# Graph attention on one core: blocks of 128 ranked nodes in full-array matmuls, against blocks of 64 in four 64x64 tiles

## The chip, the cores and the metric

The kernel runs on 1 core of one Trainium2 chip. The metric is the device time in microseconds (us) of one execution, lower is better. It is timed as the median of several executions.

## The reference

N = 2048 nodes with 128 features; `adj` is 2048x2048, `W` 128x128, `a` 1x256, all float32. Cut to what matters:

```
h     = relu(layernorm(x));  XW = h @ W
s_col = XW @ a[:128];        s_row = XW @ a[128:]
den   = exp(leaky_relu(s_row[:,None] + s_col[None,:], 0.01))   # 2048 x 2048
num   = adj @ den
att   = where(num != 0, den / num, 0)
out   = x + adj @ (att @ XW)
```

## The kernel before

`den` is never built from 2048x2048 exponentials. After factors of row and column are taken out, an entry is the larger of two products, so with the columns sorted by `s_col` each row of `den` changes its kind at one place. The kernel ranks the nodes by their column score (VectorE comparisons, counted partly by TensorE), cuts the ranked columns into 16 blocks of 128 (T = 16), and sends each of the 2048 rows to the one block in which it changes its kind. Only in this block does it need a real weight row. For all other blocks its share is one of two constants: a "carry" row, one pair for each block.

**Before the main loop** (the first 78 us): `adj` is loaded by rows, transposed on TensorE (L386), copied by ScalarE (L656) into `big`, and stored as `adj_t` in DRAM in two halves h = 0, 1 of 1024 columns i. The rank gives the index tables (VectorE L890 to L989). `carries(0)` on TensorE (L511, 128x32 tiles, four beside each other) makes the carry rows, which ScalarE copies (L716) and stores (L719). `w_sorted` (the sorted column weights) comes out of a matmul with one-hot matrices (L525), the slot tables out of `pick` (L530). `XW` goes to `xw_dram` and is later gathered in sorted order (L344) and scaled by `w_sorted` on ScalarE (L746).

**Main loop**, STEPS = 64, in two passes (h = 0 and h = 1) of S = 32 slots. A slot holds R = 126 gathered rows and 2 carry rows, all of one block. For each step g:

- GpSimd gathers the slot's 128 rows of 1024 floats from `adj_t` (L359), up to eight steps ahead; rows that a slot does not use are left out of the transfer;
- ScalarE makes the 128x128 weights `den_now` (`den`, L741), five steps ahead; the block is read from a table with `value_load`;
- TensorE (`slots`, L558) multiplies: two matmuls of 128x512, into one pair of the PSUM bank pairs;
- VectorE (`add`, L999) adds the 128x1024 result to the block's place in `big`.

A block may be complete only when the slot at which its last row can lie is added (`last_slot`, 16 slots in). Then ScalarE squares it, takes Ln and Exp (`inverse`, L755 to L759: 1/num^2), VectorE multiplies twice (`scale` L1010, `att` L1018), and TensorE adds the product with `XW` to the sums in PSUM (`product`, L571, two matmuls of 128x512). In pass 0 a block is taken every second step from step 16 to 46 (`scale_step(e)` = 2e + 16), in pass 1 one each step. `product` comes LAG = 5 steps behind. The eight 1 MB pieces of `adj_t` of half 1 are stored during pass 0 (piece k waits for step 2k), and `carries(1)` (L511) goes between its steps, two tiles a step from step 6.

**After it**: the final product `adj @ sums` (`final`, L591) has 64 matmuls of 128x512 over `adj_t` that is reloaded into `big`; the first half (32 of them) needs the sums of pass 0 and stands between the last five products, and the second half (32) stands behind the turned and scaled sums of pass 1 (L765, L580, L1025). Then four results are copied (L806), turned (L602), added to x (L1056) and stored.

Every engine works its own list in program order; semaphores order them. Float32 matmuls appear in the profile as two instructions each.

Of the kernel before, what the change touches and what calls it, by code (L numbers as in the profile page):

```python
# [13 lines left out]
ALU = mybir.AluOpType  # L14
# [20 lines left out]
def build_gnn(nc, x, adj, w, a, out):  # L35
# [10 lines left out]
    R = P - 2  # L46

    S = (N + R * T) // R
    assert S == 2 * T
# [13 lines left out]
    STEPS = 2 * S  # L63
    BLOCKS = 2 * T

    Q = H // 4
    LAG = 5
    XW_LEAD = 9
# [3 lines left out]
    H1_TURN = {0: T - 2, 1: T - 1}  # L72
    W_BC_AT = {2: (2, 4), 3: (3, 5)}
    ROWS_AT = {4: ((0, 7), (1, 4)), 5: ((2, 5), (3, 7))}
    ROW_EXP_AT = 6
    H1_CARRIES = {6 + k: (2 * k, 2 * k + 1) for k in range(T // 2)}
    H1_CARRIES_AT = 14

    def last_slot(e):
        return e // T * S + T + e % T  # L80

    def scale_step(e):
        return 2 * e + T if e < T else S + e

    def att_step(e):
        return scale_step(e) + 2

    def product_step(e):
        return scale_step(e) + LAG
# [5 lines left out]
    with ExitStack() as ctx:  # L95
# [6 lines left out]
        adj_t = [nc.dram_tensor(f"adj_t{h}", (N + 2 * T, H), F32, kind="Internal").ap() for h in range(2)]  # L102
        adj_t_rows = [v[0:N, :].rearrange("(t p) i -> p t i", p=P) for v in adj_t]
        xw_dram = nc.dram_tensor("xw_dram", (N, FO), F32, kind="Internal").ap()
# [15 lines left out]

        x_sb = reg_w[:, :].rearrange("p (t f) -> p t f", f=P)
        lo_square = reg_w[:, 0:N // 2].bitcast(BF16).rearrange("p (t r) -> p t r", r=P)
        node_in = reg_w[:, CH:CH + T * T].bitcast(BF16).rearrange("p (k t n) -> p k t n", t=T, n=T)
        lo_hot = reg_w[:, N // 2:N].bitcast(BF16).rearrange("p (t r) -> p t r", r=P)
        pick_step = reg_sq[:, 0:3 * T * S].rearrange("p (t n) -> p t n", n=3 * S)
# [5 lines left out]
        squares = [reg_sq[:, k * H:(k + 1) * H] for k in range(2)]  # L131
        scaled = [reg_n[:, k * H:(k + 1) * H] for k in range(2)]
# [3 lines left out]
        def temp(*shape):  # L136
            n = 1
            for d in shape:
                n *= d
            at = used[0]  # L140
            used[0] += n
            assert used[0] <= N
            v = reg_n[:, at:at + n]
            if len(shape) == 2:
                v = v.rearrange("p (a b) -> p a b", b=shape[1])
            return v
# [5 lines left out]
        iota_step = sb("iota_step", [P, S])  # L152
        iota_tile = sb("iota_tile", [P, T])
        iota_one = sb("iota_one", [P, T])
        node = sb("node", [P, T])
        node_skip = sb("node_skip", [P, T])
        prow = sb("prow", [P, 1])
        row_flag = sb("row_flag", [P, 4])
# [5 lines left out]
        neg_gp = sb("neg_gp", [P, T])  # L164
        w_nat = sb("w_nat", [P, T])
        w_rest = sb("w_rest", [P, T])
        w_split = sb("w_split", [P, WSORT, T], BF16)
        slot_gp = sb("slot_gp", [P, S])
        slot_np = sb("slot_np", [P, S])
        w_sorted = sb("w_sorted", [P, T])  # L170
        w_inv = sb("w_inv", [P, T])
        node_sorted = sb("node_sorted", [P, T], U32)
# [3 lines left out]
        counts = sb("counts", [P, 2, T])  # L176
        rank = sb("rank", [P, T])
        minus_lo = sb("minus_lo", [P, T])
        slot_idx = sb("slot_idx", [P, S], U32)
        block_of = sb("block_of", [P, S])  # L180
        block_int = sb("block_int", [P, S], I32)
        goes_on = sb("goes_on", [P, S])
# [3 lines left out]
        bound_in = temp(T)  # L186
        member_ext = temp(T, T + 1)
        member = temp(T, T // 2).rearrange("p a b -> p (a b)").bitcast(BF16).rearrange("p (a b) -> p a b", b=T)
        carry_w = temp(T, 2 * T)
        hit = temp(T, T)  # L190
        minus_s = temp(T)
        hi = temp(T)
        wide = temp(S, T)
        in_step = den_now[:, 0:4, :].rearrange("p a b -> p (a b)").rearrange("p (a b) -> p a b", b=S)
# [6 lines left out]
        sort_in = reg_sq[:, 3 * N // 4:3 * N // 4 + WSORT * T * T // 2].bitcast(BF16).rearrange(  # L201
# [877 lines left out]
```

## Time and profile before

| | us |
|---|---|
| median of 3 runs (346.46 to 350.33) | 347.01 |
| profiled execution, its own time | 346.12 |
| its span, first to last instruction | 344.4 |
| main loop starts (first slot) | 78.0 |
| last add of the main loop has ended, about | 266 |
| products of pass 1 have ended | 308.0 |

The span is what the rows below are read against; 1.7 us of the execution's time lie outside it. Mean granted TensorE clock: 0.978 of full speed.

### The profile page before, as it was taken

To read this page: it belongs to the slowest core of one execution; us is meant where nothing else is said; L and a number is where in the kernel's file an instruction comes from. 1 tells how busy PE (TensorE), PEld (TensorE's weight loads), DVE (VectorE), ACT (ScalarE), POOL (GpSimd) and SP (SyncE) were. 2 spreads that over 40 slices of the span, in tenths; PEclk is the share of its full clock that TensorE was granted. 3 is DMA by queue.
4 is the path that set the end of the run, shared out by engine and by line. 5 is a ranking of instruction groups with operands and counts; after the bars stand their busy time and mean duration, and the time that the engine had idled before them with its cause. 6 is when DMAs were issued, how large, how long until landed. Compare 5 with 4: busy or idle time off the path is not lost.

```text
span 344.4 us, 4769 instructions
## 1 busy us (share of the span) xinstructions
PE 316.4 (92%) x1532; PEld 168.2 (49%) x1532; DVE 217.3 (63%) x318; ACT 193.2 (56%) x297; POOL 96.6 (28%) x107
## 2 busy tenths in 40 slices
PE   8998987749999997899999999999899699999995
PEld 4998975645663332344444444334333244444442
DVE  5879969811444448899898898999999800000001
ACT  1669977043454217998877873999998700010000
POOL 2001004032675457566544453541000000000000
PEclk9999999886999999999999999999999899999998
DMA  8999999974899971258998733204736211121012
GB/s 273 420 314 386 372 416 417 416 260 173 305 412 415 403 263 32 72 149 298 311 322 269 236 117 132 69 2 155 273 123 220 88 61 61 63 71 50 10 50 61
DMA packets 28333, 73.53 MB, mean 213 GB/s; under 512 B 6547, under 2 KB 13077, under 8 KB 26261
## 3 DMA queue, kind: packets, MB, share of 16 engines
q1 hardware_dynamic: 16132, 53.55, 41.4%
q0 software_dynamic: 9728, 18.37, 15.9%
q10 hardware_dynamic: 2448, 1.31, 1.4%
q8 instruction: 12, 0.20, 0.2%
q14 instruction: 13, 0.10, 0.1%
HBM read 70.32 MB, written 19.14 MB: 260 GB/s over the span
## 4 chain that ended last, share of the span: by engine, by line
PE 77%; DMA 7%; DVE 6%; issue 4%; ACT 3%; ACTq 1%; DVEq 1%; POOLq 0%
PE ps L558 28%; PE ps L591 17%; PE ps L571 14%; PE ps L386 6%; PE ps L511 4%; PE ps L458 3%; DMA ring<-in_adj 2%; DVE big L999 2%; DMA adj_t<-den_now 2%; DMA adj_t<-reg_sq 1%; ACTq L719 1%; DMA ring<-adj_t,slot_idx 1%; PE ps L404 1%; PE ps L451 1%; PE ps L397 1%
## 5 line engine op out<-in xcount | busy, mean ns | idle before, releaser
L558 PE MATMUL ps<-ring,den_now 128*128 128x512 f32 x256 | 122.6, 610 | 10.7 <-DMA ring<-adj_t,slot_idx 5.3
L999 DVE SCALAR_TENSOR_TENSOR big<-big,goes_on,ps 128x1024 f32 x64 | 81.8, 1277 | 43.6 <-PE ps L558 43.3
L359 POOL DMA_INDIRECT ring<-adj_t,slot_idx x64 | 70.9, 1108 | 80.8 <-PE ps L558 51.7
L558 PEld LDWEIGHTS ps<-ring,den_now 128*128 128x128 f32 x256 | 45.6, 192 | 75.0 <-issue 70.5
L591 PE MATMUL ps<-big,row_bc 128*128 128x512 f32 x128 | 58.0, 609 | 5.0 <-issue 3.7
L571 PE MATMUL ps<-big,table 128*128 128x512 f32 x128 | 60.0, 593 | 0.0
L755 ACT ACTIVATE reg_sq<-big 128x1024 f32<-128x1024 f32 x32 | 33.7, 1052 | 16.5 <-DVE big L1018 11.1
L741 ACT ACTIVATE den_now<-reg_w,slot_np,slot_gp 128x128 f32 x64 | 30.7, 484 | 21.0 <-PE ps L558 11.5
L591 PEld LDWEIGHTS ps<-big,row_bc 128*128 128x128 f32 x128 | 24.6, 195 | 35.8 <-issue 34.3
L1010 DVE SCALAR_TENSOR_TENSOR reg_n<-row_bc,w_inv,big 128x1024 f32<-128x1024 f32 x32 | 41.0, 1282 | 1.5
L1018 DVE TENSOR_TENSOR big<-reg_n,reg_sq 128x1024 f32<-128x1024 f32 x32 | 39.0, 1218 | 2.2 <-ACT reg_sq L759 2.2
L656 ACT COPY big<-ps 128x512 f32<-128x512 f32 x64 | 32.5, 624 | 13.8 <-PE ps L386 13.7
L571 PEld LDWEIGHTS ps<-big,table 128*128 128x128 f32 x128 | 24.4, 190 | 30.5 <-issue 30.3
L757 ACT ACTIVATE reg_sq<-reg_sq,eps_col 128x1024 f32<-128x1024 f32 x32 | 36.7, 1148 | 1.0
L759 ACT ACTIVATE reg_sq<-reg_sq 128x1024 f32<-128x1024 f32 x32 | 33.8, 1057 | 1.0
L386 PE MATMUL ps<-ident,ring 128*128 128x128 f32 x256 | 31.8, 279 | 2.4 <-ACT big L656 1.3
L386 PEld LDWEIGHTS ps<-ident,ring 128*128 128x128 f32 x256 | 28.9, 144 | 4.6 <-issue 3.1
L1025 DVE TENSOR_TENSOR row_bc<-ps,p_nat 128x1024 f32<-128x1024 f32 x2 | 2.4, 1220 | 33.6 <-PE ps L580 33.6
L1056 DVE TENSOR_TENSOR ring<-ps,ring 128x512 f32<-128x512 f32 x4 | 2.8, 692 | 28.0 <-PE ps L602 28.0
L765 ACT COPY ring<-ps 128x512 f32<-128x512 f32 x2 | 1.2, 585 | 33.0 <-PE ps L571 33.0
L344 POOL DMA_INDIRECT table<-xw_dram,node_sorted x16 | 18.0, 1122 | 4.9 <-issue 2.7
L806 ACT COPY ring<-ps 128x512 f32<-128x512 f32 x4 | 2.3, 585 | 28.9 <-PE ps L591 28.9
(177 smaller groups left out, 210.8 us busy)
## 6 DMA issues: line engine op xcount, KB each, us to landing
ring<-in_adj SPq DMA_DIRECT2D x16, 1024.0 KB, 7.9
adj_t<-big SPq DMA_DIRECT2D x16, 1024.0 KB, 16.9
big<-adj_t SPq DMA_DIRECT2D x32, 512.0 KB, 4.0
reg_w<-in_x SPq DMA_DIRECT2D x2, 512.0 KB, 4.5
xw_dram<-table ACTq DMA_DIRECT2D x1, 1024.0 KB, 8.2
ring<-adj_t,slot_idx POOLq DMA_INDIRECT x64, 5.5
out<-ring SPq DMA_DIRECT2D x4, 256.0 KB, 2.3
table<-xw_dram,node_sorted POOLq DMA_INDIRECT x16, 4.8
```

The costliest lines, as they stand in the source:

```text
L359: nc.gpsimd.indirect_dma_start(out=half_slots[k], out_offset=None, in_=adj_t[h], in_offset=bass.IndirectOffsetOnAxis(ap=slot_idx[:, s:s + ...
L386: last = nc.tensor.transpose(ps[:, C + g, k * P:(k + 1) * P], ring[:, r % RING, t * P:(t + 1) * P], ident[:])
L558: nc.tensor.matmul(ps[:, b + c, :], den_now[:, k, :], half_slots[k][:, c * CH:(c + 1) * CH], start=True, stop=True).then_inc(num_done, 1)
L571: nc.tensor.matmul(ps[:, C + h * HC + c, :], table[:, J, 0:FO], half_of(h, J, c * CH, CH), start=(J == 0), stop=(J == T - 1), skip_group_c ...
L591: last = nc.tensor.matmul(ps[:, c, :], att_sum[:, t, :], half_of(c // HC, t, c % HC * CH, CH), start=(t == 0), stop=(t == T - 1))
L656: nc.scalar.copy(big[:, g * G:(g + 1) * G, r * P:(r + 1) * P], ps[:, C + g, :].rearrange("p (k i) -> p k i", k=G)).then_inc(adj_sb, 1)
L755: nc.scalar.activation(sq, half_of(h, J), ACT.Square).then_inc(squared, 1)
L757: nc.scalar.activation(sq, sq, ACT.Ln, bias=eps_col[:, 1:2]).then_inc(logged, 1)
L759: nc.scalar.activation(sq, sq, ACT.Exp, scale=-1.0).then_inc(recip_ok, 1)
L999: V.scalar_tensor_tensor(out=part, in0=part, scalar=goes_on[:, s:s + 1], in1=ps[:, b:b + HC, :].rearrange("p b n -> p (b n)"), op0=ALU.mul ...
L1010: V.scalar_tensor_tensor(out=scaled[e % 2], in0=row_bc[:, h * H:(h + 1) * H], scalar=w_inv[:, J:J + 1], in1=half_of(h, J), op0=ALU.max, op ...
L1018: V.tensor_tensor(half_of(h, J), scaled[e % 2], squares[e % 2], ALU.mult).then_inc(att_ok, 1)
```

## The change

Blocks have 64 nodes (B = 64, NB = 32), a half slot has 62 rows and 2 carry rows, and a pass has HS = 65 half slots in PAIRS = 33 steps of two (STEPS = 66). A step still gathers 128 rows of 1024. Its two half slots lie in partitions 0 to 63 and 64 to 127, and each is multiplied by its own 64x64 weights for each half of the 1024 columns: four matmuls in four 64x64 tiles instead of two on the full array. The results of one half slot fill one bank (partitions: column half times block row; 512 elements), so an add, a Square, an Ln, an Exp and the two multiplications each become 512 elements wide and twice as many. `product` has its two matmuls in the two 64-row tiles. `inverse`, `scale`, `att` and `product` of a block follow as soon as its last half slot can be added: in both passes the blocks lie in steps 16 to 32 of the pass, two a step. XW is scaled by the unsorted weights on ScalarE before the main loop and scattered by rank (16 indirect DMAs, 12 of them before the loop), then loaded in order. Carries have two tiles 64 columns wide of 512 elements each instead of four of 32 columns and 256 elements. `carries(1)` stands in steps 12 to 27. The final product's first half (32 units) is taken one unit a step from step 39. The 15th row block of `adj` is turned before the loop. Index tables for blocks are twice as wide, and the adds need a second table for the second half slot. The core of the diff:

```diff
-    R = P - 2
-    S = (N + R * T) // R
+    B = P // 2
+    NB = N // B
+    R = B - 2
+    HS = NB + N // R
+    PAIRS = (HS + 1) // 2
-    def scale_step(e):
-        return 2 * e + T if e < T else S + e
-    def product_step(e):
-        return scale_step(e) + LAG
+    H1_CARRIES = {12 + k: (k,) for k in range(T)}
+    SCATTERED_EARLY = 12
+    FINAL_FROM = 39
+    FINAL_UNITS = 1
+    def last_half(e):
+        return e // NB * HS + min(e % NB + HS - NB, HS - 1)
+    def inverse_at(e):
+        return e // NB * PAIRS + max((e % NB + HS - NB) // 2, PAIRS // 2)
+    def scale_at(e):
+        return inverse_at(e) + 1
+    def product_at(e):
+        return inverse_at(e) + 3
...
+            pool.wait_ge(rank_int_ok, 1)
+            pool.wait_ge(xw_scaled, T)
+            for t in range(2):
+                scatter(t)
             pool.wait_ge(hit_ok, 1)
...
+            for t in range(2, SCATTERED_EARLY):
+                scatter(t)
...
-                    for q in range(4):
-                        last = nc.tensor.matmul(ps[q * 2 * T:(q + 1) * 2 * T, bank, 0:Q], carry_w[:, t, :],
-                                                half_of(h, t, q * Q, Q),
+                    for q in range(2):
+                        last = nc.tensor.matmul(ps[q * B:(q + 1) * B, bank, :], carry_w[:, t, :],
+                                                half_of(h, t, q * CH, CH),
...
-                    pe.wait_ge(num_added, g - 1)
-                for c in range(HC):
-                    nc.tensor.matmul(ps[:, b + c, :], den_now[:, k, :], half_slots[k][:, c * CH:(c + 1) * CH],
-                                     start=True, stop=True).then_inc(num_done, 1)
+                    pe.wait_ge(num_added, halves(g - 1))
+                for r in rows_of(g):
+                    own = slice(r * B, (r + 1) * B)
+                    for c in range(HC):
+                        last = nc.tensor.matmul(ps[c * B:(c + 1) * B, b + r, :], den_now[own, k, 0:B],
+                                                half_slots[k][own, c * CH:(c + 1) * CH], start=True, stop=True)
+                    last.then_inc(num_done, 1)
...
                 for c in range(HC):
-                    nc.tensor.matmul(ps[:, C + h * HC + c, :], table[:, J, 0:FO],
-                                     half_of(h, J, c * CH, CH),
-                                     start=(J == 0), stop=(J == T - 1), skip_group_check=True).then_inc(att_used, 1)
+                    own = slice(c * B, (c + 1) * B)
+                    nc.tensor.matmul(ps[:, C + h * HC + c, :], xw_of(b)[own, :], part_of(h, b)[own, :],
+                                     start=(b == 0), stop=(b == NB - 1), skip_group_check=True).then_inc(att_used, 1)
...
+                if r == T - 4:
+                    act.wait_ge(w_clamped, 1)
+                    act.wait_ge(xw_sb, XW_BANKS)
+                    for t in range(T):
+                        nc.scalar.mul(table[:, t, 0:FO], table[:, t, 0:FO], w_nat[:, t:t + 1]).then_inc(xw_scaled, 1)
...
+                for r in rows_of(g):
+                    own = slice(r * B, (r + 1) * B)
+                    b = nc.scalar.value_load(block_int[r * B:r * B + 1, m:m + 1], min_val=0, max_val=NB - 1)
+                    nc.scalar.activation(den_now[own, k, 0:B], w_bc[own, bass.ds(b * B, B)], ACT.Relu,
+                                         bias=slot_np[own, m:m + 1], scale=slot_gp[own, m:m + 1]).then_inc(den_ok, 1)
...
+                for r in range(2):
+                    if r < len(now):
+                        scale(now[r])
+                    if r in rows_of(g):
+                        add(g, r)
+                    if r < len(now):
+                        att(now[r])
```

## Rows read from the trace of the kernel before

**Rows 1.** The profile's page: span, busy time of each engine.

```profile
span 344.4 us, 4769 instructions
PE 316.4 (92%) x1532; PEld 168.2 (49%) x1532; DVE 217.3 (63%) x318; ACT 193.2 (56%) x297; POOL 96.6 (28%) x107
```

**Rows 2.** Stages: length, busy time by engine, granted clock, DMA share, GB/s.

```profile
78.00:123.00 45.00, 44.99 (x264) 23.48 (x264) 17.33 (x14) 17.12 (x32) 24.07 (x26) 0.94 0.87 337
123.00:211.00 88.00, 84.81 (x196) 35.26 (x193) 77.27 (x65) 69.22 (x96) 50.16 (x44) 1.00 0.61 202
211.00:266.00 55.00, 52.74 (x125) 21.84 (x123) 53.35 (x45) 48.82 (x54) 10.80 (x9) 1.00 0.40 136
266.00:344.40 78.40, 69.12 (x173) 31.15 (x172) 12.58 (x13) 11.07 (x13) 0.00 (x0) 0.97 0.19 61
```

**Rows 3.** Groups: line, engine, operands, count | busy us, mean ns | idle before.

```profile
L558 PE MATMUL ps<-ring,den_now 128*128 128x512 f32 x256 | 122.6, 610 | 10.7 <-DMA ring<-adj_t,slot_idx 5.3
...
L1056 DVE TENSOR_TENSOR ring<-ps,ring 128x512 f32<-128x512 f32 x4 | 2.8, 692 | 28.0 <-PE ps L602 28.0
...
L806 ACT COPY ring<-ps 128x512 f32<-128x512 f32 x4 | 2.3, 585 | 28.9 <-PE ps L591 28.9
```

**Rows 4.** VectorE in order of time, one step of pass 1: start, length.

```profile
217.99 1.28 DVE L1010 SCALAR_TENSOR_TENSOR reg_n<-row_bc,w_inv,big 128x1024 f32<-128x1024 f32 x1
219.19 1.27 DVE L999 SCALAR_TENSOR_TENSOR big<-big,goes_on,ps 128x1024 f32 x1
220.38 1.22 DVE L1018 TENSOR_TENSOR big<-reg_n,reg_sq 128x1024 f32<-128x1024 f32 x1
221.71 1.28 DVE L1010 SCALAR_TENSOR_TENSOR reg_n<-row_bc,w_inv,big 128x1024 f32<-128x1024 f32 x1
```

**Rows 5.** ScalarE in order of time, the same step.

```profile
217.70 0.48 ACT L741 ACTIVATE den_now<-reg_w,slot_np,slot_gp 128x128 f32 x1
218.08 1.04 ACT L755 ACTIVATE reg_sq<-big 128x1024 f32<-128x1024 f32 x1
219.16 1.15 ACT L757 ACTIVATE reg_sq<-reg_sq,eps_col 128x1024 f32<-128x1024 f32 x1
220.34 1.06 ACT L759 ACTIVATE reg_sq<-reg_sq 128x1024 f32<-128x1024 f32 x1
221.30 0.48 ACT L741 ACTIVATE den_now<-reg_w,slot_np,slot_gp 128x128 f32 x1
```

**Rows 6.** The chain that ended last, TensorE's pieces: start, length, instructions.

```profile
55.07 7.09 PE ps L511 x128
...
101.69 1.00 PE ps L511 x16
102.69 1.91 PE ps L558 x4
...
140.97 1.72 PE ps L571 x4
```

**Rows 7.** TensorE near the start, 64x64 tiles: start, length, instructions.

```profile
5.22 1.47 PE L404 MATMUL ps<-den_now 64*64 64x256 f32 x24
```

**Rows 8.** Work ahead of the first slot, in order of time.

```profile
57.16 0.43 DVE L949 TENSOR_TENSOR reg_n<-reg_n 128x256 f32<-128x256 f32 x1
...
54.08 0.83 DVE L926 TENSOR_TENSOR reg_n<-reg_n,p_nat 128x256 f32<-128x256 f32 x1
...
72.96 1.77 ACT L741 ACTIVATE den_now<-reg_w,slot_np,slot_gp 128x128 f32 x3 [0.17 <-issue]
...
64.39 5.44 PE L530 MATMUL ps<-reg_sq,ring 128*128 128x96 f32 x32 [1.75 <-DVE ring L962]
...
78.01 3.75 PE L558 MATMUL ps<-ring,den_now 128*128 128x512 f32 x4 [5.28 <-DMA ring<-adj_t,slot_idx]
```

**Rows 9.** TensorE by stretches: busy, granted clock, DMA share, GB/s.

```profile
79.00:80.00 1.00, 1.00 (x3) 0.50 0.74 291
84.00:85.00 1.00, 1.00 (x6) 1.00 0.00 0
```

**Rows 10.** The chain again, behind the last product of pass 1.

```profile
308.03 0.59 ACT ring L765
```

More of the change, by code:

```diff
@@ L141, in temp, with early @@
             used[0] += n
-            assert used[0] <= N
-            v = reg_n[:, at:at + n]
+            assert used[0] <= 3 * N // 4
+            v = row_bc[:, at:at + n]
+            if len(shape) == 2:
+                v = v.rearrange("p (a b) -> p a b", b=shape[1])
+            return v
+        early_used = [3 * N // 4]
+        def early(*shape):
+            n = 1
+            for d in shape:
+                n *= d
+            at = early_used[0]
+            early_used[0] += n
+            assert early_used[0] <= N
+            v = row_bc[:, at:at + n]
             if len(shape) == 2:
@@ L368, in _ @@
                 gather(g)
-                if g == HALF_RING:
-                    pool.wait_ge(xw_stored, 16)
-                    pool.wait_ge(node_sorted_ok, 1)
-                if g >= HALF_RING and g % 2 == 0 and g < HALF_RING + 2 * T:
-                    gather_xw((g - HALF_RING) // 2)
+                if g == HALF_RING // 2 - 1:
+                    for t in range(SCATTERED_EARLY, T):
+                        scatter(t)
         @block.tensor
@@ L974, in _ @@
+            dve.wait_ge(sorted_done, 1)
+            link(V.tensor_reduce(w_sorted[:], ps[:, 1, 0:WSORT * NB].rearrange("p (k n) -> p n k", n=NB), AX_X, ALU.add))
+            pairs = w_sorted[:, :].rearrange("p (t k) -> p t k", k=2)
+            for k in range(2):
+                V.tensor_copy(w_pair[k * B:(k + 1) * B, :], pairs[k * B:(k + 1) * B, :, k]).then_inc(w_pair_ok, 1)
+            link(V.tensor_tensor(wide, by_block(first_step, PAIRS), by_tile(iota_half[:], NB), ALU.is_equal))
             link(V.tensor_reduce(begins[:], wide, AX_X, ALU.add))
@@ new lines, in _, with add @@
+            V.reciprocal(w_inv[:], w_sorted[:]).then_inc(w_inv_ok, 1)
+            def add(g, r):
+                h, m = g // PAIRS, g % PAIRS
+                i = halves(g) + r
+                bank = g % 2 * HC + r
+                at = V.value_load(block_at[r * B:r * B + 1, m:m + 1], min_val=0, max_val=(T - 1) * N + CH)
+                if i:
+                    dve.wait_ge(num_added, i)
+                dve.wait_ge(num_done, i + 1)
+                part = big_flat[:, bass.ds(at + h * H, CH)]
+                V.scalar_tensor_tensor(out=part, in0=part, scalar=goes_on[:, 2 * m + r:2 * m + r + 1],
+                                       in1=ps[:, bank, :], op0=ALU.mult, op1=ALU.add).then_inc(num_added, 1)
```

610 lines of the change are left out of this document (322 added, 288 removed).

## The prediction

> **What bounds the kernel now.** I began with the page: TensorE is busy for 92% of 344.4 us, VectorE for 63%, ScalarE for 56% [rows 1]. An average over stages hides what a stage waits for, so the second view was the busy time by stage [rows 2]. Before 78 us lie the transposes and the ranking. From 78 to 123 us (steps 0 to 15) TensorE has no gap, VectorE is busy 17 of 45 us and the DMA engines are at 87%. From 123 to 211 TensorE is busy 85 of 88 us, and VectorE 77. From 211 to 266 (steps 47 to 63) VectorE has 53.4 and TensorE 52.7 of 55 us: both are full. Behind 266 only TensorE works, 69 of 78 us. So TensorE bounds three stages, but in two of them VectorE stands close behind, and ScalarE with 49 of 55 us not far. A change that halves only TensorE's work there moves the bound; it doesn't remove it.
>
> The third view was one step of pass 1 in order of time. VectorE goes round in 3.72 us: scale to add 1.20, add to att 1.19, att to the next scale 1.33 [rows 4]. ScalarE goes round in 3.60: 0.38 for the weights, 1.08, 1.18 and 0.96 for Square, Ln and Exp [rows 5].
>
> **TensorE in the main loop.** A step's slots cost 122.6 / 64 = 1.92 us [rows 3], and four full-array instructions with nothing to switch 1.72 [rows 6]. Do four 64x64 tiles run beside each other? Near the start 24 instructions of 256 columns in such tiles take 1.47 us [rows 7], 0.06 each. On the full array an instruction of 512 columns takes 1.72 / 4 = 0.43, so one of 256 would take 0.21. The tiles overlap nearly fourfold. The new step has eight instructions of 512 in four tiles: 8 x 0.43 / 4 = 0.86 us. A block of the product has four instructions in two tiles, 0.86 us, and there are twice as many blocks: 55 us in all, as before. The slots fall from 123 to 57 us.
>
> Changing the tile shape costs something: beside the carries' tiles the slots take 1.91 instead of 1.72, and two tiles of carries 1.00 [rows 6] where alone they take 7.09 / 8 = 0.89 [rows 6]. I take 0.15 for a change, 0.30 for there and back. The Trainium skill (TensorEngine Tiling (Array Packing), Key Properties) says that a change of tiling mode drains TensorE; the trace agrees with these 0.3 us a round.
>
> The carries go the other way. Four tiles of 256 columns become two of 512, so a carries pass takes 14.2 us instead of 7.09.
>
> **VectorE and ScalarE.** The elements stay the same and the instructions double. On VectorE 512 columns take 0.69 [rows 3] against 1.22 for 1024 [rows 4], 0.53 less. The dependent wait of 0.13 between att and scale goes, as scale now works in place on another block, and with it I take 0.2 off. An add, a scale and an att then take 3.72 - 0.2 - 3 x 0.53 = 1.93 us, and a step with two blocks 3.9 (4.3 if that wait stays). On ScalarE 512 columns take 0.585 [rows 3] against 1.05, 0.47 less: a block takes 3.22 - 1.41 = 1.81. The 64x64 weights keep nearly all of their 0.38 [rows 5], I take 0.35, and there are two a step. A step with two blocks is 2 x 1.81 + 0.70 = 4.3 us.
>
> The Trainium skill (TensorEngine Tiling (Array Packing), PSUM Bottleneck) says that tiling speeds TensorE up and not the emptying of PSUM, which may become the bound. It speaks against this change, and the VectorE rows agree with it.
>
> **The new order has two kinds of step.** In steps 0 to 15 and 33 to 48 no block is ready. VectorE has two adds that wait for each other, 2 x (0.75 + 0.1) = 1.7 us. TensorE has 0.86, with a carry tile or a unit of the final product 0.86 + 0.86 + 0.3 = 2.0. ScalarE has two weights at 1.77 / 3 = 0.59 [rows 8], 1.2. GpSimd's gather stays below. In steps 16 to 32 and 49 to 65 all 32 blocks of a pass pile up, two a step: ScalarE 4.3, VectorE 3.9, TensorE 0.86 + 2 x 0.86 + 0.86 + 0.45 = 3.9. ScalarE bounds. Before, pass 0 spread its blocks over 30 steps under TensorE's cover; now the dense half of each pass is bound by the element-wise engines, and TensorE's saving can only show in the other half.
>
> **Ahead of the first slot.** This was the chain of rank, carries, store, gather, ending at 78.01. Now eight index operations on VectorE double (0.43 each for 256 elements [rows 8], about 0.27 more at 512): 2.2 us. The two that make the carry weights double their 0.83 [rows 8]: 1.7. The carries take 7.1 more. They began at 55.07 [rows 6], so they end at 55.07 + 3.9 + 14.2 = 73.2. Behind them on TensorE stand the sorted weights, about 0.9, and the picks, 5.44 [rows 8]: 79.6. Three table operations, 0.8. Then ScalarE copies a bank (0.6), makes eight weights instead of four before the second copy (8 x 0.59 and some 0.9 for the first), and copies (0.6): 87.5 us. The gather, 4.7 us from issue to its matmul before, starts at about 80 and is covered, as are twelve scatters on GpSimd (some 1.3 each), the new scaling of XW on ScalarE (16 x 0.3) and VectorE's longer tables, which end near 86.7. Without that cover the start is at 92; at best it is the gather that sets it, 84.5. What is queued behind the new wait for the eight weights is slots(0), and behind it TensorE's whole list. The clock falls in the gap to 1.2 GHz, as it had before (0.50 at 79, 1.00 at 84 [rows 9]), so this is no new loss.
>
> **The sum.** First slot: 87.5. Steps 0 to 15: DMA moved 337 x 45 = 15.2 MB in this stage at a share of 0.87 [rows 2], so the same bytes need 39 us without a gap; the store of half 1 may end some steps later, VectorE alone would need 27. I take 35 (28 to 45): 122.5. Steps 16 to 32: ScalarE 32 x 1.81 + 17 x 0.70 = 70: 192.5. Steps 33 to 48: 16 x 1.95 = 31 (27 to 43): 223.5. Steps 49 to 65: 32 x 1.81 and twelve pairs of weights = 66: 289.5. The last att and product: 1.5: 291. From the last product to the end it was 344.4 - 308.03 = 36.4 us [rows 10], with the second half of the final product in it, and nothing there is changed but a copy that becomes an addition. The first half (27.5 us) is in the loop now, where TensorE has room. Span 327.4, with the 1.7 us outside it 329.1; the median stood 0.9 us above the profiled execution, so 330 us. That is 5% faster. TensorE has lost 66 us of slots from the loop and 27 from the tail; 14 come back as carries and some 20 as changes of tile shape; the start gives up 9.5, and the rest is idle time in steps that ScalarE sets.
>
> **Rivals.** (a) *The loose steps don't get faster.* Steps 0 to 15 keep their 45 us, because eight megabytes of stores compete with the gathers, and the start is at 92. For it: DMA at 87% already. Against it: half of these bytes are paced by the steps themselves. Price 10 + 4.5, so 345 us, no change that can be told. Chance 0.13.
> (b) *The dense steps are better than priced.* ScalarE's fixed share per instruction is smaller, VectorE's 3.9 sets them, and the first stage takes 29. That is 33 x 0.4 + 6 = 19 less: 311 us. Chance 0.12.
> (c) *The 64-row tiles of the product don't overlap.* [Rows 7] shows the 64x64 form only, with 256 columns, and the product uses the 64x128 form. Then a block takes 1.72 and a dense step 0.86 + 3.44 + 0.86 + 0.45 = 5.6: TensorE sets it, 33 x 1.3 = 43 more, 373 us. It becomes slower than before as soon as a dense TensorE step exceeds 4.9 us (20 us over 33 steps). If the slots' tiles don't overlap either, it is 6.5 and more, over 400. Chance of both 0.12.
> (d) *The clock.* TensorE now waits in most steps. A gap of 5.28 us halved its clock [rows 8, 9]. The Trainium skill (TensorE: Matmul & The Clock Gate, What's actually happening) has the throttled clock as the default that activity releases, so shorter waits that repeat could hold it low. At 1.2 GHz a loose step of 2.0 becomes 3.7: 26 such steps make 44 more, 374 us. Against it: waits inside the stage from 211 to 266 left it at 1.00 [rows 2]. Chance 0.06.
>
> **How the numbers follow.** My forecast of 330 has 0.57, the rivals 0.13, 0.12, 0.12 and 0.06. A measurement of this kernel tells about 1% from no change. Faster by over 1% is the forecast, (b) and the lower edge of (a): 0.72; within 1% most of (a) and the forecast's upper edge: 0.11; slower (c), (d) and a rest: 0.17. The range goes from (b) to just past (a) with the bounds of the start and the two loose stages: 311 to 353.
>
> **What would show it.** Right: the slots' instructions overlap four deep with about 0.86 us a step; first slot near 87; ScalarE near 9 tenths in 16 + 16 dense steps of 4.3 us, and loose steps near 2; from the last product to the end 36 us. Wrong: dense steps above 5 us with TensorE full (c), a granted clock below 0.9 in the loop (d), loose steps near 2.8 with DMA full (a).

## The result and the profile after

The changed kernel takes 387.4 us, the median of four runs (386.27 to 388.49), against 346.84 for the kernel before on the same chip: a ratio of 1.114, 95% interval 1.107 to 1.122. It is slower by 11% where 5% faster was predicted. Its profiled execution took 388.49 us with a span of 386.8. One kernel below had one execution in a slow state, which its median leaves out.

The page of the changed kernel: busy time by engine, then two groups (line, engine, operands, count | busy us, mean ns | idle time before and what ended it); the line that begins "PE 36%" has the shares of the chain that ended last.

```profile
span 386.8 us, 6230 instructions
PE 306.2 (79%) x1764; PEld 130.8 (34%) x1764; DVE 257.7 (67%) x471; ACT 241.1 (62%) x458; POOL 93.5 (24%) x109
...
PE 36%; ACT 26%; DVE 13%; issue 12%; DVEq 6%; ACTq 4%; DMA 2%
...
L617 PE MATMUL ps<-ring,den_now 64*64 64x512 f32 x520 | 79.0, 672 | 64.3 <-DVE big L1099 35.5
...
L826 ACT ACTIVATE den_now<-reg_w,slot_np,slot_gp 64x64 f32 x130 | 56.7, 436 | 55.1 <-issue 48.5
```

Beside [rows 1] TensorE has lost 10 us of busy time and VectorE and ScalarE have gained 40 and 48, in a span 42 us longer. No engine is near full. The reader should stop at two entries. The chain now holds "issue" with 12% and the engines' own queues (DVEq, ACTq) with 10%. And the small weights (L826) have 55.1 us of idle time ahead of them, 48.5 of it "issue": ScalarE waited for nothing that a semaphore shows.

The stages of the changed kernel, columns as in [rows 2]: steps 0 to 15, 16 to 32, 33 to 48, 49 to the end of the last product, the rest.

```profile
88.70:136.60 47.90, 34.59 (x208) 12.16 (x208) 22.43 (x30) 23.57 (x50) 21.07 (x23) 0.76 0.97 313
136.60:221.00 84.40, 58.28 (x290) 15.99 (x288) 62.06 (x92) 68.61 (x116) 19.74 (x18) 0.98 0.25 85
221.00:263.00 42.00, 36.12 (x176) 9.70 (x176) 28.96 (x40) 23.64 (x49) 14.94 (x16) 0.92 0.81 315
263.00:350.00 87.00, 71.72 (x304) 20.93 (x303) 66.40 (x99) 70.63 (x118) 10.94 (x10) 1.00 0.34 106
350.00:386.80 36.80, 31.64 (x92) 14.95 (x90) 5.28 (x7) 2.25 (x4) 0.00 (x0) 0.97 0.15 43
```

Beside the prediction, and beside an experiment told below in which the block numbers are constants (all in us of the profiled span; a stage ends where the first slot of the next begins):

| stage | predicted | after | constants |
|---|---|---|---|
| to the first slot | 87.5 | 88.7 | 83.8 |
| steps 0 to 15 | 35 | 47.9 | 40.6 |
| steps 16 to 32 | 70 | 84.4 | 73.5 |
| steps 33 to 48 | 31 | 42.0 | 39.4 |
| steps 49 to 65, last product | 67.5 | 87.0 | 79.3 |
| from there to the end | 36.4 | 36.8 | 36.8 |
| span | 327.4 | 386.8 | 353.4 |

All but 1.6 us of the loss against the prediction is in the main loop. The next view is the chain in steps 0 to 15 of the changed kernel: start, length, what.

```profile
99.17 0.75 DVE big L1099
99.92 0.94 DVEq L1093
...
100.89 0.19 DVEq L1093
...
101.35 0.75 DVE big L1099
...
103.45 0.75 DVE big L1099
```

L1093 is the `value_load` that fetches the address of an add's block into a register. It is two things in the trace, the load (TENSOR_LOAD) and then 0.19 us of arithmetic on the register with its bounds check. The adds (0.75) follow each other every 2.1 to 2.2 us, and more than half of that is the register. One dense step of ScalarE, in order of time:

```profile
164.99 0.44 ACT L826 ACTIVATE den_now<-reg_w,slot_np,slot_gp 64x64 f32 x1 [0.19 <-issue]
165.82 0.43 ACT L826 ACTIVATE den_now<-reg_w,slot_np,slot_gp 64x64 f32 x1 [0.39 <-issue]
166.28 0.63 ACT L836 ACTIVATE reg_sq<-big 128x512 f32<-128x512 f32 x1
...
168.23 0.61 ACT L836 ACTIVATE reg_sq<-big 128x512 f32<-128x512 f32 x1
...
169.63 0.63 ACT L840 ACTIVATE reg_sq<-reg_sq 128x512 f32<-128x512 f32 x1
170.44 0.44 ACT L826 ACTIVATE den_now<-reg_w,slot_np,slot_gp 64x64 f32 x1 [0.19 <-issue]
```

The step takes 170.44 - 164.99 = 5.45 us instead of 4.3. The two gaps of 0.19 and 0.39 are loads that the instruction ahead doesn't cover; a block takes 1.95 (166.28 to 168.23), not 1.81.

Finally the loads themselves, by line and stretch: duration in ns, shortest/median/longest. First the kernel before, VectorE and ScalarE, at 95 to 102 us (DMA near full) and at 230 to 260 us.

```profile
L993 DVEq TENSOR_LOAD <-block_int x3: 1421/1524/1604, 94.9 to 101.9; - x3
L740 ACTq TENSOR_LOAD <-block_int x3: 1447/1478/1589, 96.5 to 102.0; - x3
L993 DVEq TENSOR_LOAD <-block_int x7: 300/303/320, 232.9 to 256.3; - x7
L740 ACTq TENSOR_LOAD <-block_int x6: 273/274/283, 231.4 to 251.1; - x6
```

Then the changed kernel, at 98 to 126 and at 246 to 268 us.

```profile
L1093 DVEq TENSOR_LOAD <-block_at x17: 515/1301/1881, 97.2 to 125.3; - x17
L825 ACTq TENSOR_LOAD <-block_int x19: 445/1054/1760, 97.9 to 125.9; - x19
L1093 DVEq TENSOR_LOAD <-block_at x20: 516/522/529, 245.7 to 267.5; - x20
L825 ACTq TENSOR_LOAD <-block_int x14: 447/454/469, 245.6 to 261.5; - x14
```

In both kernels the loads of 1.0 to 1.9 us lie in the stretch in which the DMA engines are near full and the stores of `adj_t` run; the short ones are 0.3 before and 0.5 after. A full DMA alone doesn't make them long. From 222 to 246 us of the changed kernel, in the first part of steps 33 to 48, the gathers and the reloads of `adj_t` fill the DMA engines, no store runs, and the loads are short (the columns of the first line as in [rows 2]):

```profile
222.00:246.00 24.00, 18.16 (x96) 5.32 (x88) 16.64 (x23) 16.06 (x33) 6.92 (x7) 0.88 1.03 409
L1093 DVEq TENSOR_LOAD <-block_at x17: 318/523/530, 222.3 to 245.7; - x17
```

The Trainium skill (DMA: Bandwidth & Descriptors, Latency and other measured facts) gives about 600 ns as the floor of a tensor_load; the quiet loads of both kernels go below it, down to 0.27 us, so the measurement decides.

### The profile page after: what moved, and what is told of

Its sections match the earlier page's. It is cut to its first block, busy times and chain, and to the rows that moved or that the text cites. A ratio compares the mean times of both kernels' runs of the same rounds, so it can differ in the third digit from the quotient of the medians.

```text
span 386.8 us, 6230 instructions
## 1 busy us (share of the span) xinstructions
PE 306.2 (79%) x1764; PEld 130.8 (34%) x1764; DVE 257.7 (67%) x471; ACT 241.1 (62%) x458; POOL 93.5 (24%) x109
## 4 chain that ended last, share of the span: by engine, by line
PE 36%; ACT 26%; DVE 13%; issue 12%; DVEq 6%; ACTq 4%; DMA 2%
DVE big L1099 9%; ACT reg_sq L838 9%; ACT reg_sq L836 8%; PE ps L675 7%; PE ps L617 6%; DVEq L1093 5%; PE ps L449 5%; PE ps L574 4%; ACT den_now L826 4%; PE ps L635 3%; ACT reg_sq L840 3%; ACTq L825 3%; PE ps L664 2%; DMA ring<-in_adj 2%; PE ps L467 1%
## 5 line engine op out<-in xcount | busy, mean ns | idle before, releaser
L617 PE MATMUL ps<-ring,den_now 64*64 64x512 f32 x520 | 79.0, 672 | 64.3 <-DVE big L1099 35.5
L1099 DVE SCALAR_TENSOR_TENSOR big<-big,goes_on,ps 128x512 f32 x130 | 97.2, 747 | 48.9 <-PE ps L617 17.4
L826 ACT ACTIVATE den_now<-reg_w,slot_np,slot_gp 64x64 f32 x130 | 56.7, 436 | 55.1 <-issue 48.5
L1109 DVE SCALAR_TENSOR_TENSOR big<-row_bc,w_inv,big 128x512 f32<-128x512 f32 x64 | 47.9, 748 | 28.9 <-ACT reg_sq L836 28.9
L838 ACT ACTIVATE reg_sq<-reg_sq,eps_col 128x512 f32<-128x512 f32 x64 | 46.2, 722 | 2.1
L836 ACT ACTIVATE reg_sq<-big 128x512 f32<-128x512 f32 x64 | 39.7, 620 | 10.9 <-DVE big L1099 9.1
L1116 DVE TENSOR_TENSOR big<-big,reg_sq 128x512 f32<-128x512 f32 x64 | 43.9, 687 | 1.2 <-ACT reg_sq L840 1.2
L840 ACT ACTIVATE reg_sq<-reg_sq 128x512 f32<-128x512 f32 x64 | 40.3, 630 | 2.0
L635 PE MATMUL ps<-big,reg_n 64*128 64x512 f32 x128 | 35.9, 673 | 0.0
L635 PE MATMUL ps<-big,table 64*128 64x512 f32 x128 | 32.3, 618 | 0.0
L635 PEld LDWEIGHTS ps<-big,reg_n 64*128 64x128 f32 x128 | 11.8, 203 | 23.6 <-issue 11.2
```

Of the source, the lines that this page charges most:

```text
L617: last = nc.tensor.matmul(ps[c * B:(c + 1) * B, b + r, :], den_now[own, k, 0:B], half_slots[k][own, c * CH:(c + 1) * CH], start=True, stop ...
L635: nc.tensor.matmul(ps[:, C + h * HC + c, :], xw_of(b)[own, :], part_of(h, b)[own, :], start=(b == 0), stop=(b == NB - 1), skip_group_check ...
L826: nc.scalar.activation(den_now[own, k, 0:B], w_bc[own, bass.ds(b * B, B)], ACT.Relu, bias=slot_np[own, m:m + 1], scale=slot_gp[own, m:m + ...
L836: nc.scalar.activation(sq, part_of(h, b), ACT.Square).then_inc(squared, 1)
L838: nc.scalar.activation(sq, sq, ACT.Ln, bias=eps_col[:, 1:2]).then_inc(logged, 1)
L840: nc.scalar.activation(sq, sq, ACT.Exp, scale=-1.0).then_inc(recip_ok, 1)
```

## Experiments

Each kernel was timed against the kernel before on the same chip; the medians of that one were 347 to 348 us. Theory V, formed from the rows above: the register loads, 130 on each of VectorE and ScalarE instead of 64, make most of the loss. Its rival, theory W: the instructions of half the width make it, each with a fixed share that doesn't halve. Each kernel named below is the changed one with the edit shown, unless it says otherwise.

### The loads taken away, on one engine, on the other, on both, and in the kernel before

```diff
-                    b = nc.scalar.value_load(block_int[r * B:r * B + 1, m:m + 1], ...)
+                    b = max(0, 2 * m + r - (HS - NB))
...
-                at = V.value_load(block_at[r * B:r * B + 1, m:m + 1], ...)
+                b = max(0, i % HS - (HS - NB))
+                at = b // 2 * N + b % 2 * CH
```

The constants name other blocks than the data ask for, in all four kernels; the instructions and their sizes stay. The fourth is the kernel before with `J = max(0, s - T)`.

Both engines: 

> The changed kernel with the block numbers of add and of the ScalarE weights written as constants instead of loaded from the tables (the blocks are then not the right ones, all instructions else stay). Theory V (the register loads of VectorE and ScalarE are exposed, 1.03 us an add in quiet stretches and about 2.1 under full DMA): dense steps fall from 5.45 to about 4.85 us, the first 16 steps from 48 to about 34, together some 33 us less, 355. Theory W (the halved widths alone, with their fixed shares, make it slow): within 6 us of 387.

VectorE alone: 

> Constants for VectorE's adds only. Theory V: the loose steps of pass 0 get faster (48 to about 37 us), the dense steps stay at 5.45, as ScalarE sets them: 376. Theory W: 387, no change.

ScalarE alone: 

> Constants for ScalarE's weights only. Theory V: the dense steps fall from 5.45 to about 4.85 us, 33 x 0.6 = 20 less, and the loose steps stay: 367. Theory W: 387, no change.

The kernel before: 

> Control: the kernel before with the block numbers as constants (not the right blocks). Theory V: its one load a step on each engine lies under TensorE's 1.72 us and under instructions of 1024 columns, so 345 to 347, no change. Theory W says the same. If it gains over 5 us, loads were exposed in the kernel before too, and the difference is smaller than thought.

| constants on | us | ratio to before, 95% |
|---|---|---|
| both | 355.54 | 1.023 (1.018 to 1.029) |
| VectorE | 381.39 | 1.100 (1.094 to 1.106) |
| ScalarE | 367.43 | 1.056 (1.051 to 1.061) |
| the kernel before, both | 346.76 | 0.997 (0.994 to 1.001) |

So the loads with their arithmetic cost the changed kernel (1.114 - 1.023) x 347 = 32 us and the kernel before nothing that can be measured. VectorE's alone are worth 5 us and not the 11 expected: steps 0 to 15 fall from 47.9 to 41.0, but steps 16 to 32, which ScalarE sets, get 3.5 longer. ScalarE's alone are worth 20, the number expected, but only 15 of them lie in the two dense stages; 5 lie ahead of the first slot, where eight weights now follow each other at 0.46 us instead of 0.82. The remaining 7 of the 32 come only with both. Steps 0 to 15 of the kernel with both, and the slots' group on its page:

```profile
83.83:124.40 40.57, 28.75 (x212) 10.65 (x212) 25.17 (x36) 23.23 (x50) 24.04 (x25) 0.92 0.97 344
...
L617 PE MATMUL ps<-ring,den_now 64*64 64x512 f32 x520 | 73.9, 630 | 36.5 <-ACT den_now L826 22.0
```

The stage is at 40.6, not at the expected 34, with the DMA share at 0.97, and the gathers are now 31% of the chain in it: the transfers are near the floor that the prediction gave as 39 us. The granted clock is back at 0.92 from 0.76, so the low clock followed from the longer waits that the loads made and wasn't their cause. TensorE's slots now wait mostly for weights (22.0 us) where they waited for adds (35.5). One dense step of its ScalarE:

```profile
153.07 0.88 ACT L826 ACTIVATE den_now<-reg_w,slot_np,slot_gp 64x64 f32<-64x64 f32 x2
153.98 0.63 ACT L836 ACTIVATE reg_sq<-big 128x512 f32<-128x512 f32 x1
...
157.87 0.88 ACT L826 ACTIVATE den_now<-reg_w,slot_np,slot_gp 64x64 f32<-64x64 f32 x2
```

The gaps are gone and the step takes 4.80: two blocks of 1.95 and two weights of 0.45. It isn't the predicted 4.3, and the kernel is still 2.3% above the one before (1.8 to 2.9), which theory V leaves open.

### The same number of loads in the kernel before

If the number of loads were all, the kernel before would suffer from it too. Here it issues each load of both engines twice, 128 in all on each.

```diff
                 J = V.value_load(block_int[0:1, s:s + 1], min_val=0, max_val=T - 1)
+                J = V.value_load(block_int[0:1, s:s + 1], min_val=0, max_val=T - 1)
```

> The kernel before with every register load of the main loop on VectorE and ScalarE issued twice, so 128 on each engine as in the changed kernel (130), with nothing else changed. Theory (a load is free while it runs behind an instruction of 1.2 us, and the changed kernel pays because 512-wide instructions and waits leave it bare): 348 us, within 1% of the kernel before, since two loads with their arithmetic take 1.0 us in all and a step of VectorE has 3.6 us of wide instructions. Rival (every load costs its own time on its engine): 64 more loads at 0.3 to 0.5 us on the engine that bounds steps 47 to 63, and 16 at 1 us or more in steps 0 to 15 where VectorE has room: 6 to 10 us more, 354 to 358.

Measured: 354.32 us, ratio 1.019 (1.013 to 1.024). The measured time lies in the rival's range, and my expectation of no cost was wrong. Its VectorE in pass 1, where [rows 4] have a step of 3.72 us without a gap:

```profile
264.25 1.28 DVE L1012 SCALAR_TENSOR_TENSOR reg_n<-row_bc,w_inv,big 128x1024 f32<-128x1024 f32 x1
265.72 1.28 DVE L1001 SCALAR_TENSOR_TENSOR big<-big,goes_on,ps 128x1024 f32 x1 [0.18 <-issue]
...
268.24 1.28 DVE L1012 SCALAR_TENSOR_TENSOR reg_n<-row_bc,w_inv,big 128x1024 f32<-128x1024 f32 x1
```

A step is 268.24 - 264.25 = 3.99 here. The add starts 1.47 us after the start of the instruction ahead of it, as long as two loads of 0.30 with 0.18 of arithmetic each and the small steps between them take, where it was 1.20. From step 47 to the last product that makes 4.5 us of the 9.8 by which the two profiled spans differ; 2.3 lie ahead of the first slot. The cover of a load is thus the one instruction ahead of it: its duration comes off, and the rest is bare. One load fits behind 1.28 us, two don't, and the step pays the bare 0.27, not the 0.6 of a second load with its arithmetic; so the rival's reason, that every load costs its own time, isn't quite right either. In the changed kernel even one doesn't: its add stands behind another add of 0.75, and at 0.52 a load it needs 1.05, the period of the quiet loose steps (VectorE, pass 1).

```profile
250.24 0.75 DVE L1099 SCALAR_TENSOR_TENSOR big<-big,goes_on,ps 128x512 f32 x1 [0.30 <-DVE big L1099]
251.29 0.75 DVE L1099 SCALAR_TENSOR_TENSOR big<-big,goes_on,ps 128x512 f32 x1 [0.30 <-DVE big L1099]
```

The view names the add before as what ended the idle time; with constants two adds are done in 1.53 us, so the wait for the add ahead is not it. ScalarE's rows above fit the same rule: 0.83 us from weight to weight (164.99 to 165.82) and 0.81 from the start of the Exp to the weight behind it (169.63 to 170.44).

### Fewer loads, and the arithmetic behind them

One load instruction can fill four registers. `loaded` keeps them for four steps.

```diff
-                at = V.value_load(block_at[r * B:r * B + 1, m:m + 1], min_val=0, ...)
+                at = loaded(mybir.EngineType.DVE, block_at, h, r, m, (T - 1) * N + CH)
...
+                held[engine, h, r, g] = nc.values_load_multi_w_load_instructions(
+                    table[r * B:r * B + 1, 4 * g:last], engines=[engine], min_val=0, max_val=most)[1]
```

Four values a load, with the bounds check of each: 

> The changed kernel, complete, but each register load takes the block numbers of one half slot for four steps (two loads for four steps instead of eight, on each engine). Theory V (the loads are exposed, 32 us): most of what the constants gave comes back, 360 (357 to 365). Rival: the register arithmetic behind a load, which stays once for each value, is what costs; then it gains only some 10 us, 375 or more.

The same without the check (`skip_runtime_bounds_check_because=...`): 

> The changed kernel, complete, with one load for four steps of a half slot and no arithmetic behind it. Theory V2: the four loads' arithmetic that stood in one piece and stopped both engines (390 with it) is gone, and a quarter of the loads is left: 361 (358 to 366), beside 355.5 with constants. Rival (the clumped loads themselves stop the step): 375 or more.

One value a load as in the changed kernel, without the check: 

> The changed kernel, complete, without the register arithmetic (a check of the bounds, 0.19 us on VectorE, 0.15 on ScalarE, and the gaps around it) behind each load; one load for each value as in the change. Theory V2 (a load costs itself and the arithmetic behind it, one after the other in the engine's queue): dense steps lose 0.4 us (13 in all), adds under DMA 0.26 each (8), 366. Rival (only the load itself is exposed): 385 or more.

| | us | ratio to before, 95% |
|---|---|---|
| 4 values, check | 389.93 | 1.121 (1.115 to 1.127) |
| 1 value, no check | 369.6 | 1.060 (1.052 to 1.067) |
| 4 values, no check | 360.82 | 1.039 (1.031 to 1.048) |

The first missed its 360 by 30 us; the other two came within 4 us of what was expected, 366 and 361. The chain of the first shows why, on ScalarE behind an Exp (L851); L301 is the load:

```profile
169.97 0.49 ACT reg_sq L851
170.49 0.15 ACTq L301
170.71 0.15 ACTq L301
170.94 0.15 ACTq L301
171.17 0.15 ACTq L301
171.49 0.44 ACT den_now L837
```

The load is hidden and the four checks stand bare behind it, 1 us in one piece. Without them the same kernel gains 29 us. So of the 32 us of the registers some (1.114 - 1.060) x 347 = 19 are the arithmetic, and about 7 more the three quarters of the loads that four at a time saves.

### Fewer instructions

`inverse` and `att` work on a pair of blocks at once, 1024 wide as before the change; products come as early as the later block of the pair allows.

```diff
-                nc.scalar.activation(sq, part_of(h, b), ACT.Square).then_inc(squared, 1)
+                nc.scalar.activation(sq, half_of(k // T, k % T), ACT.Square).then_inc(squared, 1)
...
-                V.tensor_tensor(part, part, squares[e % 4], ALU.mult).then_inc(att_ok, 1)
+                V.tensor_tensor(part, part, reg_sq[:, k % 2 * H:(k % 2 + 1) * H], ALU.mult).then_inc(att_ok, 1)
```

> The changed kernel with Square, Ln, Exp and att on two blocks at once (1024 columns, as before the change); loads as in the change. Theory V+W (the rest of the dense step is the fixed share of half-wide instructions): a dense step falls from 5.45 to about 4.6 us, 33 x 0.8 = 27 less, 360. Rival: the width costs nothing, 385.

Measured: 362.19 us, ratio 1.044 (1.038 to 1.050). The loads are all there, and the kernel gains 25 us: a dense step falls from 5.45 to 4.37, and 32 of them would be worth 35 us. The two costs are partly the same time, as a wider instruction also covers more of a load. The pairs are worth something beside the registers too: with four values a load and no checks they take 10.7 us off steps 16 to 32 and 6.1 off the end of pass 1 (the kernels of 360.82 and, below, 341.83 us), and in all, with an earlier copy told below, 19 us come off.

### Where the DMA traffic lies

Long loads and a full DMA go together in both kernels. To test it, the eight stores of `adj_t` of half 1 are moved from steps 0 to 14 to steps 12 to 26.

```diff
-                if k:
-                    sp.wait_ge(num_done, halves(2 * k))
+                sp.wait_ge(num_done, halves(2 * k + 12))
                 store_piece(1, k)
```

(The two loads of XW go ahead of them, and the reloads wait for the last store.)

> The changed kernel with the eight stores of the second half of adj_t moved from steps 0 to 14 to steps 12 to 26. Theory (DMA traffic lengthens the register loads, and the loads set the loose steps): in steps 0 to 11 the DMA share falls from 0.97 to about 0.6, the median load on VectorE there from 1.3 us to about 0.6, and steps 0 to 15 from 47.9 us to 36 (28 to 40); the dense steps 16 to 32 get the traffic and go from 84.4 to 90 (84 to 97). The whole is 382 us (374 to 392). Rival (the traffic itself, the gathers behind the stores, sets steps 0 to 15): they fall as well, but the median load does not. Second rival (the loads are long in steps 0 to 15 for another reason, the low TensorE clock or the start of the pass): the stage stays at 46 to 48 us and the loads stay above 1 us.

Measured: 381.44 us, ratio 1.100 (1.093 to 1.107). The loads between 98 and 126 us, to be laid beside the changed kernel's above:

```profile
L1093 DVEq TENSOR_LOAD <-block_at x25: 515/528/1048, 98.0 to 125.4; - x25
L825 ACTq TENSOR_LOAD <-block_int x27: 445/453/872, 97.9 to 122.6; - x27
```

The windows from the first add of step 0 to that of step 16, and to that of step 33, first the changed kernel:

```profile
90.81:139.07 48.26, 34.78 (x216) 12.27 (x219) 23.92 (x32) 21.48 (x46) 21.00 (x22) 0.78 0.99 323
139.07:230.21 91.14, 63.56 (x308) 17.65 (x303) 66.62 (x98) 76.32 (x130) 20.29 (x19) 0.96 0.31 109
```

and with the stores late:

```profile
90.23:128.07 37.84, 31.17 (x216) 11.12 (x219) 23.91 (x32) 21.36 (x46) 21.42 (x22) 0.90 0.96 295
128.07:220.29 92.22, 64.87 (x308) 17.86 (x300) 66.58 (x99) 76.34 (x130) 19.35 (x19) 0.94 0.42 155
```

The median load fell from 1.30 to 0.53 and the stage by 10 us, of which the next gave back 1. The traffic of the stores does lengthen the loads, and the loads set this stage: in the chain of steps 0 to 15 VectorE's loads fall from 20.9% to 2.2%, and the gathers come up with 28% instead. In the changed kernel no slot of these steps waits for a gather, which speaks against the first rival. One part of the expectation failed: in steps 0 to 11 the DMA share was to fall to 0.6, and it is 0.96 (90.23 to 118.65 us, 272 GB/s, no load above 0.54 us). So it isn't a busy DMA by itself, as the stretch from 222 to 246 us above showed too, but the stores, or stores and gathers together; which of the two, the runs don't tell.

### Versions that use it

Three more edits join the four values a load and the pairs: the second bank of column weights is copied ahead of the first weights and no longer behind eight of them (`early`), the blocks of pass 0 are spread over steps 17 to 39 (`spread`, inverse_at = T + 1 + e // 2 * 3 // 2 with the final units from step 46), and the stores late. A milder spread ends at step 35 (5 // 4 in place of 3 // 2, final units from step 42); two of the expectations call the two spreads 24 and 20 steps. All of these are complete kernels.

With checks, early: 

> Both together, and the second bank of column weights copied before the first eight weights are made. Theory V+W: dense steps 4.2 us, 360 - 21 - 3 = 336, faster than the kernel before. Rival (TensorE or the transfers come up next as soon as the dense steps get shorter): 345 or more.

With checks, early, spread: 

> The same with the 32 blocks of pass 0 spread over steps 17 to 39 instead of 17 to 32, and the final product's units from step 46. Theory (the pile of blocks leaves ScalarE idle in the loose steps): pass 0 and the loose steps lose 11 us, seven units more behind the loop cost 7: 332. Rival: the position of the blocks doesn't matter, within 2 us of the kernel without it.

Without checks, early: 

> The same with Square, Ln, Exp and att on two blocks at once and the second bank of column weights copied first. Theory V2+W: 361 - 21 - 3 = 337, faster than the kernel before. Rival (TensorE or the transfers come next): 345 or more.

Without checks, early, spread: 

> The same with the blocks of pass 0 spread over steps 17 to 39 and the final product's units from step 46. Theory: as between the two kernels with the arithmetic kept (371.3 and 366.2), 5 less: 332.

Without checks, early, the milder spread: 

> The same fastest kernel with its old stores, and the blocks of pass 0 spread over 20 steps instead of 24. Between no spreading (341.8) and 24 steps (339.7): 340 us (337 to 343), no difference from either that can be told.

Without checks, early, spread, stores late: 

> The fastest complete kernel so far (four block numbers a load without the runtime bounds check, element-wise work on pairs of blocks, the first weights early, blocks of pass 0 spread over 24 steps) with the stores of the second half moved to steps 12 to 26. Its loads are a quarter in number, so the traffic matters less. Theory: steps 0 to 15 fall by 4 to 8 us, the dense steps give 2 to 4 back: 336 us (331 to 341), against 339.7. Rival (steps 0 to 15 are bound by TensorE's or VectorE's own work there, or the late stores hold up the gathers of pass 1, which wait for the last of them): 340 to 350.

| | us | ratio to before, 95% |
|---|---|---|
| checks, early | 371.29 | 1.068 (1.063 to 1.074) |
| checks, early, spread | 365.86 | 1.052 (1.046 to 1.059) |
| no checks, early | 341.83 | 0.982 (0.977 to 0.987) |
| no checks, early, spread | 339.71 | 0.977 (0.973 to 0.981) |
| the same, milder spread | 341.2 | 0.980 (0.974 to 0.986) |
| spread, stores late | 335.26 | 0.963 (0.958 to 0.969) |

The first two missed by 35 and 34 us, for the reason told under the four checks: taking the checks away gives 29 and 26. Without checks they are still 5 and 8 us above what was expected; the last two came in their ranges, though of the last one only the total did: against the same kernel with its old stores, steps 0 to 15 fell by 3 us and not 4 to 8, and the dense steps gave nothing back. The spread is worth nothing certain without checks (the intervals overlap). The last is the fastest, 3.7% below the kernel before, so the new tiling does gain once the element-wise engines are relieved. The late stores weren't tried in the kernel before; without them the gain is 2.3%. Its dense steps with pairs and no bare register work, ScalarE (from the kernel without checks, early):

```profile
156.69 0.88 ACT L838 ACTIVATE den_now<-reg_w,slot_np,slot_gp 64x64 f32 x2
157.59 1.06 ACT L847 ACTIVATE reg_sq<-big 128x1024 f32<-128x1024 f32 x1
...
160.83 0.88 ACT L838 ACTIVATE den_now<-reg_w,slot_np,slot_gp 64x64 f32 x2
```

A step is 4.14 us, and in the fastest version TensorE is the bound again from step 49 on: it is busy 77.8 of the 79.0 us from 218 to 297.

## Why the prediction was wrong

**Right.** The first slot (88.7, predicted 87.5) and the tail (36.8, predicted 36.4). ScalarE sets the dense steps, as predicted. The overlap of the tiles, here in step 64:

```profile
332.45 1.09 PE L617 MATMUL ps<-ring,den_now 64*64 64x512 f32 x8
333.47 1.99 PE L635 MATMUL ps<-big,reg_n 64*128 64x512 f32 x8
```

Eight slot instructions take 1.02 us to the next start with the change of shape (predicted 0.86 + 0.15), two blocks of the product take 1.99 (predicted 1.72, without a change), so rival (c) is out: the dense steps are above 5 us, its sign, but TensorE is busy for only 58 of 84 us in them. The Trainium skill (TensorEngine Tiling (Array Packing), PSUM Bottleneck) says that emptying PSUM may become the bound once tiling has sped up TensorE; the trace agrees in part. TensorE waits 35.5 us for the adds that empty PSUM, but with constants, where the adds take as long as before, it waits mostly for weights: what held it up was less the emptying than the register load ahead of each add.

**The step that failed** is the pricing of the doubled instructions under "VectorE and ScalarE", and the "two adds that wait for each other, 2 x (0.75 + 0.1) = 1.7 us". It counted the elements' instructions and put at nothing the register load that each add and each weight brings. The runs showed 32 us for them. They were free in the kernel before, as its control with constants shows, because one instruction of 1.2 us stood ahead of each; the change halves exactly this cover. [Rows 4, 5], where no gap is seen, made me put them at nothing. [Rows 8] had the sign: there weights stand behind each other with 0.17 us of idle time "<-issue", and take 0.59 each instead of the 0.38 of [rows 5]. The prediction used both figures, the first for loose steps and the second for dense ones, and didn't ask what lies between them.

By stages:

- to the first slot: 88.7 instead of 87.5. The eight weights follow each other at 0.82 instead of 0.59, the register load again; without it the start is at 83.8. (The terms of the prediction add up to 87.2.)
- steps 0 to 15: 47.9 instead of 35. With constants 40.6, so 7 of the 13 us are the registers. The other 6 are a mis-sized term: the prediction worked out 39 us for the bytes of this stage and then took 35, because the stores might end later. Rival (a) gave this stage 45 us and blamed the stores for competing with the gathers. The stores are the cause in part, but by the loads that they lengthen: without them in steps 0 to 11 the stage takes 37.1 from first slot to first slot, at nearly the same DMA share.
- the dense steps: 5.45 instead of 4.3. Of the 1.15, 0.65 are bare loads and their arithmetic (5.45 - 4.80), 0.28 is the block at 1.95 instead of 1.81 and 0.20 the weights at 0.45 instead of 0.35. The block was mis-sized by taking the 0.47 that halving saves from a copy; Square, Ln and Exp each save 0.43.
- steps 33 to 48: 42.0 instead of 31. The pace is right in its quiet part, two adds in 2.1 us, but the blocks of steps 16 to 32 are not done when their slots are: ScalarE still works on the last of them at 229 us, eight after the stage began. With constants too it takes 39.4. The prediction priced each stage as if it began clean.
- the end of pass 1: 87.0 instead of 67.5. Even without the registers it is 79.3, 11.8 above the prediction: 2.7 until ScalarE's first block, 6.1 because its blocks and weights take 72.1 instead of 66, and 3.0 from its last Exp to the end of the last product, 4.5 instead of 1.5. TensorE has no gap in the 12.5 us behind the last slot: at the end ScalarE makes no more weights and finishes two blocks in 3.87 us, less than the 1.02 + 1.9 + 1.06 = 4.0 of TensorE's step.

**The sum.** By stage the misses are 1.2, 12.9, 14.4, 11.0, 19.5 and 0.4, 59.4 us together. The registers are 386.8 - 353.4 = 33.4 of them. The other 26 are there with constants as well. In the order of time ScalarE's blocks and weights make 14 of them (78.1 and 72.1 us in the two passes, for 70 and 66), the way from the first slot of each pass's stage to the first block 11 (43.3 and 2.7, for 35 and nothing), and the last product 3; the earlier start gives back 3.7, and 1.5 lie elsewhere. That the 14 come from the smaller instructions fits the 17 that the pairs take off these stages. Rival (d), the clock, occurred in part: 0.76 in steps 0 to 15. It went back to 0.92 with constants, and no run shows a cost of its own.

**Open.** Whether stores, or stores and gathers together, lengthen the loads. And why a quiet load takes 0.52 and 0.45 in the changed kernel and 0.30 and 0.27 in the one before. The trace has a strong hint. The changed kernel reads in turn from partition 0 and partition 64, with one exception: the last step of pass 0 has one half slot, so the first load of pass 1 reads from partition 0 just as the load ahead of it did. This one load of 130 is short on both engines, 0.318 us on VectorE (the shortest in the line of 222 to 246 us above) and on ScalarE:

```profile
L825 ACTq TENSOR_LOAD <-block_int x1: 290/290/290, 201.4 to 201.4; - x1
```

It is the same load in every kernel with half slots that has loads. In the kernel before all loads read from partition 0, and outside the stretch of stores and gathers only the first of all is long (0.56 and 0.47). So the 0.2 us seem to be the price of a change of partition, paid by all but one of the loads here; a kernel with all block numbers in one partition, which would test it, wasn't run.

## What to carry to other kernels

When a change makes instructions shorter and more numerous, count also what each one drags along in its engine's queue: a block number from a table costs a register load and its check, hidden only by the one instruction ahead. If the same instruction has two prices in the rows, ask what lies between them. In the profile this shows as idle time "<-issue" and as DVEq or ACTq in the chain, never as a busy engine. And price the stage that follows a dense one with the backlog that the dense one leaves.

## What the runs showed of the hardware

A `value_load` was a load of 0.27 to 0.32 us in quiet stretches where the load ahead read from the same partition and 0.45 to 0.53 where it read from another, and of 1.0 to 1.9 while megabyte stores and gathers ran together; at 409 GB/s of gathers and reloads without stores it stayed at 0.52. On top came 0.15 (ScalarE) or 0.19 (VectorE) of arithmetic and 0.2 to 0.3 of small steps. A load of four values took 0.48 and 0.56, only 0.03 longer than one, but its four checks stood behind each other, 0.22 apart. Four 64x64 tiles ran beside each other with 512 columns (eight instructions in 1.02 us), as did two 64x128 ones (eight in 1.99). A half-wide ScalarE instruction cost 0.54 to 0.76 start to start against 0.97 to 1.18 for the full one.
